# Turning h by DMA in the down pass of an FP4 feed-forward layer, with GpSimd scaling both parts of h

**Trace summary.** One profiled execution on the slowest core, in us unless ns is written; L12 is line 12 of the kernel. 1 busy time (PEld: TensorE's weight loads), 2 busy tenths in 40 slices (PEclk: granted clock), 3 DMA queues, 4 the chain that ended last, 5 costly groups with the idle time before them and its releaser, 6 DMA issues.

```text
span 1566.1 us, 26584 instructions; the slowest of 8 cores (1548.5 to 1566.1 us)
## 1 busy us (share of the span) xinstructions
PE 1358.6 (87%) x8800; PEld 749.2 (48%) x8800; DVE 1118.4 (71%) x1518; ACT 797.0 (51%) x1013; POOL 349.2 (22%) x365
## 2 busy tenths in 40 slices
PE   0466878999896999887999999957999999999996
PEld 0232334555553554455666666623555555545453
DVE  7976885888747999745666667655776776776762
ACT  5674554888744565524555555533334434434431
POOL 5551223665511323301221122110000000000000
PEclk9978999999997999998999999979999999999998
DMA  7569987678743599614223321173011001001000
GB/s 202 154 183 188 186 137 220 183 236 283 230 169 115 182 298 329 203 54 155 92 106 119 155 92 55 55 282 121 28 40 42 28 28 55 28 28 44 25 14 27
DMA packets 53574, 202.50 MB, mean 129 GB/s; under 512 B 6144, under 2 KB 8448, under 8 KB 48448
## 3 DMA queue, kind: packets, MB, share of 16 engines
q1 hardware_dynamic: 52896, 192.15, 37.1%
q0 software_dynamic: 544, 8.65, 4.9%
HBM read 143.89 MB, written 73.92 MB: 139 GB/s over the span
## 4 chain that ended last, share of the span: by engine, by line
PE 61%; DVE 20%; issue 8%; DMA 6%; ACT 3%; DVEq 1%; POOL 1%; SPq 0%; ACTq 0%; POOLq 0%
PE psd L639 10%; PE psg L618 10%; PE psu L618 10%; PE psP L706 6%; PE psg L550 5%; PE psu L550 5%; DMA s_h<-hc 5%; PE psd L574 4%; PE psP L727 4%; DVE bmh L1265 3%; DVE hq L1283 2%; DVE wbm L1265 2%; PE psT L524 2%; PE psT L594 2%; PE psP L820 2%
## 5 line engine op out<-in xcount | busy, mean ns | idle before, releaser
L1620 POOL TENSOR_TENSOR wl<-wl,wiv 128x1024 f32<-128x1024 f32 (+1 forms) x68 | 175.3, 2578 | 150.4 <-DVE wiv L1271 150.4
L550 PE MATMUL psg<-Wcg,xqT 128*128 128x512 bf16 (+1 forms) x768 | 177.8, 377 | 8.0 <-DVE hc L1330 5.7
L618 PE MATMUL psg<-Wg,xqT 128*128 128x512 bf16 (+1 forms) x768 | 168.8, 363 | 4.1 <-DVE hA L1433 2.7
L550 PE MATMUL psu<-Wcu,xqT 128*128 128x512 bf16 (+1 forms) x768 | 169.9, 365 | 0.0
L618 PE MATMUL psu<-Wu,xqT 128*128 128x512 bf16 (+1 forms) x768 | 168.5, 362 | 0.0
L574 PE MATMUL psd<-Wd,hqT 128*128 128x512 bf16 x704 | 158.8, 382 | 0.0
L639 PE MATMUL psd<-Wd,hqT 128*128 128x512 bf16 x704 | 157.0, 383 | 1.4 <-ACT hqT L1091 1.4
L524 PE MATMUL psT<-ident,wq 128*128 128x128 bf16 x528 | 46.3, 237 | 85.9 <-DVE wq L1283 59.5
L550 PEld LDWEIGHTS psu<-Wcu,xqT 128*128 128x128 bf16 x768 | 76.2, 99 | 79.2 <-issue 2.8
L1653 POOL TENSOR_SCALAR rs<-mv 128x1 f32<-128x1 f32 x32 | 6.9, 215 | 476.3 <-DVE mv L1409 396.7
L618 PEld LDWEIGHTS psu<-Wu,xqT 128*128 128x128 bf16 x768 | 75.4, 98 | 77.8 <-issue 1.6
(11 more groups left out here) (138 smaller groups left out, 2529.4 us busy)
## 6 DMA issues: line engine op xcount, KB each, us to landing
hin<-s_h SPq DMA_DIRECT2D x16, 1408.0 KB, 9.5
s_h<-hc SPq DMA_DIRECT2D x80, 256.0 KB, 5.3
xin<-x SPq DMA_DIRECT2D x32, 512.0 KB, 9.5
wl<-wgate SPq DMA_DIRECT2D x22, 512.0 KB, 4.4
wl<-wup SPq DMA_DIRECT2D x22, 512.0 KB, 4.4
wl<-wdown SPq DMA_DIRECT2D x16, 512.0 KB, 5.0
s_x<-xin SPq DMA_DIRECT2D x16, 512.0 KB, 7.4
xl<-s_x SPq DMA_DIRECT2D x16, 512.0 KB, 8.2
```

Of the source, the lines that this page charges most:

```text
L550: m = t.matmul(ps[n % 3][:, 0:mw], xqT0[i][:, kk * 128:(kk + 1) * 128], Wc[w][c % 3][:, kk * mw:(kk + 1) * mw], start=(kk == 0), stop=(kk ...
L618: m = t.matmul(ps[n % 2][:, 0:mw], xT[:, kk * 128:(kk + 1) * 128], z["W" + w][:, DK * m0 + kk * mw:DK * m0 + (kk + 1) * mw], start=(kk == ...
L1620: done(g.tensor_tensor(wb(x), wb(x), over16(iv, nb), ALU.mult), scaled or name + "_scaled", *key)
```

**Timings so far.**

| | before |
|---|---|
| median of 2 runs | 1569.84 us (1566.9 to 1572.79) |
| profiled execution | 1567.64 us, span of its slowest core 1566.1 us |
| busy over the span | TensorE 87%, VectorE 71%, ScalarE 51%, GpSimd 22% |
| scaling part B on GpSimd (128 x 1280), most calls | 3.42 us |
| load of one h tile, issue to landing | 1,408 KB, 9.5 us |

**Task.**

```python
def fp4_quant_dequant(x):                      # blocks of 16 along the last dim
    xb = x.reshape(shape[:-1] + (shape[-1] // 16, 16))
    scale = jnp.maximum(jnp.max(jnp.abs(xb), -1, keepdims=True) / 6.0, 1e-12)
    idx = jnp.searchsorted(_MID, jnp.abs(xb / scale))
    return (_GRID[idx] * jnp.sign(xb / scale) * scale).reshape(shape)

def fp4_linear(x, w):
    return jnp.einsum('bsk,nk->bsn', fp4_quant_dequant(x), fp4_quant_dequant(w))

def ffn(x, w_gate, w_up, w_down):              # 1024 -> 2816 -> 1024
    h = silu(fp4_linear(x, w_gate)) * fp4_linear(x, w_up)
    return fp4_linear(h, w_down)

x = L0_attn_x                                  # (8, 2048, 1024)
x = x + 0.5 * ffn(layernorm(x), w_gate, w_up, w_down)
x = x + attention(layernorm(x), ...)           # causal linear attention, 16 heads of 64
x = x + 0.5 * ffn(layernorm(x), w_gate, w_up, w_down)
```

**Change tried.** A DMA transpose on the SyncE queue, from SBUF to SBUF, writes `hqT0` from `hq0`, one for each part of each tile; TensorE's transposes and ScalarE's copies of h go. Part A is scaled as part B was: VectorE makes only the reciprocals, GpSimd multiplies, and ScalarE makes a pass for the power of two before the rounding.

```diff
+    by_block = lambda ap: ap.rearrange("p (k q) -> p k q", q=128)
...
     def down_traffic(y):
+        def turn_h(k, p):
+            o, w = HP[p]
+            y.wait_ge(*at("hq_made0", k, p))
+            if k >= 2:
+                y.wait_ge(*at("down0", k - 2))
+            landed(y.dma_start_transpose(out=by_block(hqT0[k % 2][:, o:o + w]),
+                                         in_=hq0[:, o:o + w]), f"h{p}_turned0", k)
+
         for k in range(NT + 2):
+            if k < NT:
+                turn_h(k, "A")
+                turn_h(k, "B")
             if k + 3 < NT:
-                y.wait_ge(*at("hq_made0", k, "B"))
                 load_h(y, k + 3)
...
     def down_tensor(t):
-        def h_turn(i, qs):
-            for q in qs:
-                t.wait_ge(*at("hq_made0", i, "AB"[q > 0]))
-                turn0(t, ("h", i, q), hq0, 8 * q, 8 if q < 2 else 6)
-
-        h_turn(0, (0, 1, 2))
         for i in range(NT):
-            t.wait_ge(*at("turned_out0", TURN0[("h", i, 2)]))
+            t.wait_ge(*at("hA_turned0", i))
+            t.wait_ge(*at("hB_turned0", i))
...
             for hf in range(2):
-                if i + 1 < NT:
-                    h_turn(i + 1, ((0,), (1, 2))[hf])
                 for kk in range(NKI):
...
     def round_h0(s, k, p):
-        if p == "A":
-            round_bits(s, h_half(k, p), "h0", k, p)
-        else:
-            lower_round(s, h_half(k, p), "h0", k, p, scaled="h0B_scaled")
+        lower_round(s, h_half(k, p), "h0", k, p, scaled=f"h0{p}_scaled")

     def down_scalar(s):
-        def h_out(i, q):
-            u = TURN0[("h", i, q)]
-            w = 1024 if q < 2 else 768
-            s.wait_ge(*at("turned0", u))
-            if i >= 2:
-                s.wait_ge(*at("down0", i - 2))
-            done(s.copy(hqT0[i % 2][:, q * 1024:q * 1024 + w], psT[u % 2][:, 0:w]),
-                 "turned_out0", u)
-
         for k in range(1, NT + 1):
             if 1 < k < NT:
                 round_h0(s, k, "A")
-            h_out(k - 1, 0)
             if k < NT:
                 round_h0(s, k, "B")
-            h_out(k - 1, 1)
-            h_out(k - 1, 2)
...
     def inverse_h0(v, k, p):
         v.wait_ge(*at(f"ld_hin{k % 3}", k))
         if k >= 1:
-            v.wait_ge(*at("h0_scaled" if p == "A" else "h0B_scaled", k - 1, p))
-        (block_scale if p == "A" else block_inverse)(
+            v.wait_ge(*at(f"h0{p}_scaled", k - 1, p))
+        block_inverse(
             v, "h0", h_half(k, p), HP[p][1] // 16, bmh0, shh0[p][k % 2], ivh0[p], k, p)

     def grid_h0(v, k, p):
         o, w = HP[p]
         v.wait_ge(*at("h0_rounded", k, p))
         if k >= 1:
-            v.wait_ge(*at("turned0", TURN0[("h", k - 1, 1 if p == "A" else 2)]))
+            v.wait_ge(*at(f"h{p}_turned0", k - 1))
...
     def down_pool(g):
         for k in range(1, NT):
-            scale_h0(g, k)
+            if k >= 2:
+                scale_h0(g, k, "A")
+            scale_h0(g, k, "B")
```

More of the change, by code:

```diff
@@ L586, in turns0 @@
             out += [("w", i) for i in grids_in(s - 1)]
-        return out + [("h", i, q) for i in range(NT) for q in range(3)]
+        return out
     def turn1(t, key, src, s0, n):
@@ L1621, in scale_blocks, with scale_h0 @@
              scaled or name + "_scaled", *key)
-    def scale_h0(g, k):
-        scale_blocks(g, h_half(k, "B"), ivh0["B"], HP["B"][1] // 16, "h0", k, "B", scaled="h0B_scaled")
+    def scale_h0(g, k, p):
+        scale_blocks(g, h_half(k, p), ivh0[p], HP[p][1] // 16, "h0", k, p, scaled=f"h0{p}_scaled")
     def up_pool(g):
@@ L1641, in up_pool @@
                 scale_blocks(g, wl[i % 5][:, 0:w], wiv[i % 2], w // 16, "w", i)
-            if HSTEP.get(s) == (0, "B"):
-                scale_h0(g, 0)
+            if s in HSTEP:
+                scale_h0(g, *HSTEP[s])
     def down_pool(g):
         for k in range(1, NT):
-            scale_h0(g, k)
+            if k >= 2:
+                scale_h0(g, k, "A")
+            scale_h0(g, k, "B")
             if k >= NT - 3:
```

**Estimate beforehand.** TensorE and VectorE set the down pass's pace, with DMA close behind; added DMA turns make weight-loading tiles DMA-bound. Terms +23, -8 and +4 us sum to +19 us, giving 1589 us, range 1556 to 1650.

**Effect.** The edit cost 2.0% of the run time.

The changed kernel takes 1603.26 us (median of 11 runs) against 1568.28 us (median of 10 runs); the ratio is 1.0198, 95% interval 1.0162 to 1.0234, so about 31 us slower. The ratio goes by the fast runs, nine of each kernel with means of 1569.8 and 1600.9 us; the medians also hold the others, in which the cores of one die ran at a lower clock. The profiled execution took 1607.15 us, span of its slowest core 1605.6 us.

A forecast was written before the change was run, and what follows sets the result against it.

The forecast's parts named there:

- The price of a turn: Down pass, DMA engines: transposing h adds 704 KB per tile, taken as 3.5 us, between 2.2 at full and 4.5 at half rate.
- The tiles with weights: Eight down-pass tiles also loading 1 MB of attention weights: transfers grow from about 10.7 to 14.2 us, above 11.3; +23 us.
- The tiles without weights: About six down-pass tiles without attention-weight loads: TensorE and VectorE are relieved, each tile gains 1.4 us; -8 us.
- GpSimd and ScalarE: Down pass: GpSimd gains about 4.1 us a tile, 7.5 in all; ScalarE trades copies for one pass; neither sets the pace.
- The +4 us at the start and the end: Start and end of the down pass: a DMA turn takes some 2 us longer than TensorE's with its copy; +4 us.
- The in-order queue: DMA queue in the down pass: weights, x and h queued before a turn delay it; no separate size given.

**Why the prediction was right in its cause, and where its terms missed.**

**What sets the end.** The forecast was 1589 us, slower by 19 to 21 us because turns by DMA land on full DMA engines; measured were 1603.26 us, a ratio of 1.0198, some 31 us. The main cause is the one named: sixteen DMA engines that the down pass already used for 0.85 to 1.00 of the time cannot carry the turns beside the 8 MB of attention weights that are loaded in the same tiles. The down pass, from its first to its last product on one core, went from 179.0 to 207.1 us. With the weights moved behind the last turn it was 180.8 us and the kernel took 1576.64 us; the same move on the kernel without DMA turns changed nothing (ratio 0.9999, 0.9989 to 1.0009). With the turn by DMA alone, the scaling left on VectorE, the pass was 208.0 us and the kernel took 1604.42 us (four runs, 1592.63 to 1626.15). The direction and the cause were right, the size was not: the loss is half as large again as forecast. The largest chance, 0.54, stood on a change within 2%; 1.0198 lies at the edge of that and its interval (1.0162 to 1.0234) reaches beyond, so part of its coming true is luck.

**The price of a turn** was taken as 3.5 us of all DMA engines for 704 KB, between full and half rate. Beside loads that was too small: with only turns and h loads running, the engines were busy 8.9 us a tile, of which 4.5 us are the 1,408 KB of h at 321 GB/s, so 4.4 us are the turns; what the queue's packets took more over the whole kernel gives 3.8. With nothing else in flight, 384 KB of a turn took 1.74 us, 3.2 us for 704 KB by proportion, so the price rises beside loads. The Trainium skill, "Advanced Engine Details and Errata", section "X-Bar Transpose (TRN2)", says that TRN2 transpose DMAs are as fast as regular ones, at 350 to 400 GB/s expected. The measurement differs: 704 KB in 4.4 us are 164 GB/s, half of the plain loads' rate in this kernel, and 384 KB in 1.74 us are 226 GB/s.

**The tiles with weights** were to go from 11.30 to 14.2 us, 10.7 of loads and 3.5 of turns, +23 us for eight. On the slowest core of the profile seven of them took 16.1 us each, 7 x 4.8 = +34 us; on another, whose pass was 203.9 us, 15.2 us. This is the term with the largest error, and both of its parts were too small. In the seven tiles the engines were taken for 1.03 x 112.89 = 116 us and moved 278 GB/s, 31.4 MB. The turns are 5.0 MB of that; the other 26.3 MB at 321 GB/s are 82 us, 11.7 us a tile, and 4.9 us a tile are left for the turns (together a little above 16.1, as the records of packets overlap). (The h, x and weights of a tile are 3,456 KB, 11.0 us at that rate; the attention's first inputs come on top.)

**The tiles without weights** were to gain 1.4 us each, -8 us for six. This step failed for half of them. Tiles 1 to 3 did gain: 10.1 us, with VectorE busy for 29.16 of 30.42 us and TensorE for all of it, -3.5 us for three. But tiles 4 to 6 also move x in and out and the attention's first inputs, and with the turns that already fills the DMA engines (share 1.02): 13.4 us each on the slowest core, +6 us for three. The sum over that core, -3.5 + 6 + 34 = +36.5 us, is near the 35.5 us by which its pass is longer than that of the slowest core before (214.4 against 178.9). The median core lost 28.

**GpSimd and ScalarE** were said not to set the pace. Inside the pass that held: GpSimd was busy for 41 to 75% of the time, and its scaling of part A took 2.81 us in the median where 4.1 were forecast. The forecast left out the last slots of the up pass, where ScalarE's queue is in program order and the rounding of part A stands before the next `silu`. With the scaling alone moved to GpSimd, that step took 8.1 instead of 4.2 us from its scaling to the next `hc`, the tile of h that the up pass makes, and the kernel 1575.08 us (ratio 1.0045), although the pass itself became shorter, 174.4 against 179.0 us.

**The +4 us at the start and the end** rested on a turn by DMA taking 2 us longer than one by TensorE with its copy. No run shows that, and at the start the reverse was measured. From the first block maximum of h to the first weight load of the down product 45.1 us passed before the change; with the turn by DMA alone it was 40.5 us, with the scaling alone on GpSimd 54.2 us, with both 48.8 us. The +3.7 us of the two together lie near the +4 by luck: a gain of 4.6 us by the turn and a loss of 9 us by the scaling, and neither was in the forecast. How much the end costs was not taken apart.

**The in-order queue** was named as what lets loads delay a turn. It does carry the wait: SyncE held two turns for 14.68 us and issued the next h load only then. But it is not the cause. With the loads of h, x and weights on ScalarE's queue, the kernel took 1636.85 us and a turn up to 31.7 us to land, because the engines then moved packets of the two queues one for one (643 against 645 in 6 us), small ones of the turn against large ones of the loads. The Trainium skill, "DMA: Bandwidth & Descriptors", section "Rules for kernel authors", says that spreading DMAs over issuing engines for bandwidth does not help, as all run on the same 16 DMA engines; this run agrees, with 1636.85 against 1603.26 us.

**What to carry to other kernels.**

Before work moves from a compute engine to DMA, read the DMA share of the very stretch it lands in, and price the transfer by its own kind of packet: here 704 KB of transposes of some 250 B a packet cost about as much beside loads as 1,408 KB of plain loads (4.4 and 4.5 us of all engines). A stretch at 0.85 to 1.00 had no room even where compute engines set its pace; look first for bulk loads there that nothing needs yet, since the same 8 MB a few tiles later cost nothing in the kernel without turns and saved 27 us in the one with them. And follow a moved operation to every place it runs: the scaling that was harmless in the steady loop, where the pass became 4.6 us shorter, made the way to the first product 9 us longer.

**What the runs showed of the hardware beyond that.**

- The issue instruction of a DMA transpose is long on its own sequencer: 1.2 us at least, 2.96 us in the median, up to 11.84 us with the DMA engines full, while a plain load of 1,408 KB took 0.32 to 0.46 us to issue. Whatever stands behind it in the queue waits: the next load of h was issued at 588.19 us, behind two turns begun at 573.36.
- Two queues shared the DMA engines packet for packet, not by order of issue or by bytes. With the plain loads on a second queue, 6 us with a turn in flight held 643 packets (0.17 MB) of its queue and 645 (1.58 MB) of the other, and the longest landing of a turn on the slowest core went from 15.8 to 31.7 us.
- A turn's packets cost more beside loads: 1.74 us of all engines for 384 KB alone, 4.4 us for 704 KB beside loads of h (an estimate, with those loads at 321 GB/s).
- TensorE paid for its idle time in clock: after 6.29 us without work 44 matmuls took 11.39 us; the granted clock was 0.50, the lower of its two levels (1.2 GHz), from 588.2 to 592.8 us, and 0.83 on average over the weight-loading tiles. In the kernel before, at 1.00, the same work is two halves of 4.91 us. It cost little here: behind these matmuls TensorE waited another 6.18 us for the next turn.
